# Building the stacked Q and K tiles through rows in DRAM instead of from SBUF to SBUF

**Trace summary.** One profiled execution on the slowest core, in us unless ns is written; L12 is line 12 of the kernel. 1 busy time (PEld: TensorE's weight loads), 2 busy tenths in 40 slices (PEclk: granted clock), 3 DMA queues, 4 the chain that ended last, 5 costly groups with the idle time before them and its releaser, 6 DMA issues.

```text
span 745.0 us, 16443 instructions
## 1 busy us (share of the span) xinstructions
PE 728.4 (98%) x6106; PEld 349.5 (47%) x6106; DVE 467.3 (63%) x936; ACT 597.7 (80%) x679; POOL 16.9 (2%) x21
## 2 busy tenths in 40 slices
PE   9899999999999999999999999999999999999995
PEld 5532333473334733356333753437333473333485
DVE  4533676468754787447774578555775468654876
ACT  3598798868998599976999679886889859999963
POOL 0000000000000000000000000000000000000000
PEclk9999999999999999999999999999999999999999
DMA  8996698236972389524793339923597027871001
GB/s 272 171 192 156 162 184 146 77 57 170 188 151 48 65 179 192 125 46 128 141 185 102 56 125 182 152 76 56 150 194 163 6 50 191 184 163 58 1 1 60
DMA packets 42195, 93.23 MB, mean 125 GB/s; under 512 B 10928, under 2 KB 23728, under 8 KB 38832
## 3 DMA queue, kind: packets, MB, share of 16 engines
q1 hardware_dynamic: 42032, 92.52, 56.8%
q10 hardware_dynamic: 128, 0.26, 0.3%
HBM read 38.21 MB, written 4.19 MB: 57 GB/s over the span
## 4 chain that ended last, share of the span: by engine, by line
issue 95%; PE 3%; DVE 1%; POOL 0%; POOLq 0%
PE slot L405 1%; PE bank L427 1%; PE slot L427 1%; POOL rstd L289 0%; DVE ctx_s L947 0%; DVE ctx_s L1099 0%; DVE ctx_s L1110 0%; POOLq L291 0%; PE bank L358 0%; POOLq L289 0%; DVE flag L1297 0%; POOL minus_half L284 0%; DVE small L1295 0%; POOLq L1391 0%
## 5 line engine op out<-in xcount | busy, mean ns | idle before, releaser
L791 ACT ACTIVATE probs<-slot 128x1024 f32<-128x1024 f32 x512 | 483.3, 1031 | 48.5 <-PE slot L381 45.9
L392 PE MATMUL bank<-probs,v_aug 128*32 128x512 f32 x2048 | 254.5, 597 | 0.1
L381 PE MATMUL slot<-q_stack,k_stack 64*128 64x512 f32 x1024 | 178.9, 438 | 5.6 <-ACT probs L791 3.6
L381 PEld LDWEIGHTS slot<-q_stack,k_stack 64*128 64x128 f32 x1024 | 82.8, 184 | 159.8 <-ACT probs L791 130.7
L392 PEld LDWEIGHTS bank<-probs,v_aug 128*32 128x32 f32 x2048 | 55.6, 109 | 97.0 <-issue 73.5
L405 PE MATMUL slot<-x_parts,w_sign 128*128 128x512 f32 x256 | 72.0, 414 | 0.0
L341 PE MATMUL bank<-wv,ctx_s 128*32 128x256 f32 x1024 | 67.6, 383 | 0.0
L802 ACT ACTIVATE hf<-slot,b_s,alpha 128x512 f32<-128x512 f32 x48 | 36.6, 776 | 30.6 <-DVE h_parts L1083 28.3
L405 PEld LDWEIGHTS slot<-x_parts,w_sign 128*128 128x128 f32 x256 | 45.8, 188 | 14.6 <-issue 7.4
L416 PEld LDWEIGHTS slot<-w_sign,h_parts 128*128 128x128 f32 x384 | 50.1, 188 | 4.9 <-DVE h_parts L1083 2.2
L416 PE MATMUL slot<-w_sign,h_parts 128*128 128x256 f32 x384 | 52.0, 283 | 0.0
(11 more groups left out here) (130 smaller groups left out, 588.6 us busy)
## 6 DMA issues: line engine op xcount, KB each, us to landing
k_stack<-k_split SPq DMA_DIRECT2D x200, 128.0 KB, 4.6
q_stack<-q_split SPq DMA_DIRECT2D x252, 64.0 KB, 2.8
stage<-in_mask SPq DMA_DIRECT2D x16, 512.0 KB, 4.5
xnT<-in_mask SPq DMA_DIRECT2D x16, 512.0 KB, 5.9
ctx_s<-in_ctx_t SPq DMA_DIRECT2D x7, 1024.0 KB, 4.9
k_stack<-k_split SPq DMA_DIRECT2D x112, 64.0 KB, 2.3
xn<-in_x SPq DMA_DIRECT2D x9, 512.0 KB, 3.5
y<-in_x SPq DMA_DIRECT2D x7, 512.0 KB, 4.7
```

The costliest lines, as they stand in the source:

```text
L381: done = nc.tensor.matmul(slot_of(e, last)[:, a * S:(a + 1) * S], k_stack[ROWS * a:ROWS * (a + 1), p, kc * P:(kc + 1) * P], q_stack[ROWS * ...
L392: last = nc.tensor.matmul(bank[g % 2][32 * h:32 * h + 32, :], v_aug[:, kc, g % 2, (g // 2) * GH + h, :], probs[:, e % 8, (h % 2) * S:(h % ...
L791: nc.scalar.activation(probs[:, e % 8, :], slot_of(e, last)[:], ACT.Exp, scale=SCALE).then_inc(exp_done, 1)
```

**Old kernel.**

| | before |
|---|---|
| median of 3 runs | 746.72 us (746.6 to 747.1) |
| profiled execution | 746.74 us, span 745.0 us |
| PE busy | 728.4 us (98%) |
| ACT busy | 597.7 us (80%) |
| DVE busy | 467.3 us (63%) |
| mean granted TensorE clock | 0.998 |
| DMA moved | 93.23 MB; main queue 56.8% of 16 engines' span |
| HBM read, written | 38.21 MB, 4.19 MB |
| `k_stack<-k_split` transfers | 200 of 128 KB, 112 of 64 KB |
| `q_stack<-q_split` transfers | 252 of 64 KB |

**Reference program.**

```python
def layernorm(x): return (x - mean(x)) / sqrt(var(x) + 1e-5)
def attention(hs, ctx, mask):                      # hs 8x512x256, ctx 8x1024x256
    q, k, v = heads(hs @ Wq.T + bq), heads(ctx @ Wk.T + bk), heads(ctx @ Wv.T + bv)
    scores = einsum('bhnd,bhtd->bhnt', q, k) / sqrt(16) + mask[:, None]
    return merge(softmax(scores) @ v) @ Wo.T + bo
def ffn(x):                                        # 256 -> 1024 -> 256
    bw1, bw2 = (mean(abs(w), axis=1, keepdims=True) * sign(w) for w in (w1, w2))
    return gelu(x @ bw1.T + b1) @ bw2.T + b2
x = x + attention(layernorm(x), ctx, mask)
x = x + ffn(layernorm(x))
```

**Modification.** Apart from the first stack of the first batch, which is built as before, each batch's `q_split` and `k_split` are written whole into two DRAM arrays, each part twice, so that the rows of one group's stack (each channel four times) lie next to one another there. A stack is then read by one transfer of 128 partitions for K (two for group 0's halves) and one for Q. SyncE waits for the writes before it issues the reads. The order of a stack's 64 rows changes in the same way for Q and K. ScalarE now waits for the writes, and no longer for all stacks, before it overwrites the split tiles. In the first batch, all rows are written before the stack of group 1 is read.

```diff
-STACK = 16 * 16
-STACK_0 = 16 * 24
+STACK = 16 * 2
+STACK_0 = 16 * 3
+FIRST_STACK = 16 * 16
+ROWS_Q, ROWS_K = 16 * 2, 16 * 4
...
+        q_rows = nc.dram_tensor("q_rows", (P, 2, 2, CT, S), F32).ap()
+        k_rows = nc.dram_tensor("k_rows", (P, 2, 2, CT, T), F32).ap()
...
+            def write_q():
+                for copy in range(2):
+                    sp.dma_start(q_rows[:, :, copy, :, :], q_split[:]).then_inc(q_written, 16)
+
+            def write_k(at):
+                for copy in range(2):
+                    sp.dma_start(k_rows[:, copy, :, :, at], k_split[:, :, :, at]).then_inc(k_written, 16)
+
+            def stack_q(g):
+                sp.dma_start(q_stack[:, 2 * g:2 * g + 2, :].bitcast(F32),
+                             q_rows.rearrange("p a c t n -> (p a c) t n")[P * g:P * (g + 1), :, :]
+                             ).then_inc(stack_ready[g], 16)
+
+            def stack_k(g, at=slice(0, T)):
+                sp.dma_start(k_stack[:, 2 * g:2 * g + 2, at].bitcast(F32),
+                             k_rows.rearrange("p c a t n -> (p c a) t n")[P * g:P * (g + 1), :, at]
+                             ).then_inc(stack_ready[g], 16)
...
             sp.wait_ge(k_lo, 4)
-            stack_k(0)
+            first_k()
             sp.wait_ge(q_lo, 2)
-            stack_q(0, range(2))
+            first_q(range(2))
             load_x(1, xn, x_loaded)
-            stack(1)
-            stack(2)
+            write_k(slice(0, T))
+            write_q()
+            sp.wait_ge(k_written, ROWS_K // 2)
+            sp.wait_ge(q_written, ROWS_Q)
+            for g in range(1, NG):
+                stack(g)
             sp.wait_ge(v_ready, NV)
             load_ctx(1)
-            stack(3)
...
                 if not last:
+                    for g in range(NG):
+                        sp.wait_ge(stack_ready[g], stacked(g, n))
                     sp.wait_ge(q_lo, 2 * n + 4)
+                    write_q()
+                    sp.wait_ge(k_lo, 4 * n + 6)
+                    write_k(slice(0, S))
+                    sp.wait_ge(q_written, ROWS_Q * n + 2 * ROWS_Q)
                     stack_q(0)
-                    sp.wait_ge(k_lo, 4 * n + 6)
+                    sp.wait_ge(k_written, ROWS_K * n + ROWS_K)
                     stack_k(0, slice(0, S))
...
                     sp.wait_ge(k_lo, 4 * n + 8)
+                    write_k(slice(S, T))
+                    sp.wait_ge(k_written, ROWS_K * n + ROWS_K + ROWS_K // 2)
                     stack_k(0, slice(S, T))
...
-            def stacks_built(b):
-                for g in range(NG):
-                    act.wait_ge(stack_ready[g], stacked(g, b))
+            def rows_written(b):
+                if isinstance(b, int) and b == 0:
+                    act.wait_ge(stack_ready[0], FIRST_STACK)
+                act.wait_ge(k_written, ROWS_K * b + ROWS_K // 2)
+                act.wait_ge(q_written, ROWS_Q * b + ROWS_Q)
```

More of the change, by code:

```diff
@@ L103, in stacked @@
         def stacked(g, b):
-            return STACK_0 * b + STACK if g == 0 else STACK * b + STACK
+            return STACK_0 * b + FIRST_STACK if g == 0 else STACK * b + STACK
         def up_bank(m):
@@ L118, in layer @@
         stack_ready = [sem(f"stack_ready{g}") for g in range(NG)]
+        q_written, k_written = sem("q_written"), sem("k_written")
         mean_w_set, exponent_set, abs_ready, w2_used = sem("mean_w_set"), sem("exponent_set"), sem("abs_ready"), sem("w2_used")
@@ L157, in store, with first_q, first_k @@
                 sp.dma_start(out[b].rearrange("(m p) c -> p m c", p=P), xn2[:]).then_inc(xn2_free, 16)
-            def stack_q(g, rows=range(4)):
+            def first_q(rows):
                 for r in rows:
                     for odd in range(2):
[L162 to L166, removed]
+                        sp.dma_start(q_stack[ROWS * odd + DH * r:ROWS * odd + DH * (r + 1), 0:2, :].bitcast(F32),
+                                     q_split[DH * odd:DH * (odd + 1), r // 2, :, :]).then_inc(stack_ready[0], 16)
+            def first_k():
                 for r in range(4):
                     for odd in range(2):
-                        sp.dma_start(k_stack[ROWS * odd + DH * r:ROWS * odd + DH * (r + 1), 2 * g:2 * g + 2, at].bitcast(F32),
-                                     k_split[DH * (2 * g + odd):DH * (2 * g + odd + 1), r % 2, :, at]
-                                     ).then_inc(stack_ready[g], 16)
+                        sp.dma_start(k_stack[ROWS * odd + DH * r:ROWS * odd + DH * (r + 1), 0:2, :].bitcast(F32),
+                                     k_split[DH * odd:DH * (odd + 1), r % 2, :, :]).then_inc(stack_ready[0], 16)
+            def write_q():
[12 more added lines that the diff above has]
+                             ).then_inc(stack_ready[g], 16)
             def stack(g):
@@ L270, in _ @@
                     sp.wait_ge(q_lo, 2 * b + 2)
+                    write_k(slice(0, S))
+                    write_k(slice(S, T))
+                    write_q()
+                    sp.wait_ge(k_written, ROWS_K * b + ROWS_K // 2)
+                    sp.wait_ge(q_written, ROWS_Q * b + ROWS_Q)
                     stack_k(0, slice(0, S))
@@ L826, in iteration @@
                     exps(n, 4, 35, last)
-                    stacks_built(n)
+                    rows_written(n)
                     k_high(n + 1, 0, bank[0])
```

**After the run.** Run time went up by 2.7%.

With the change the kernel takes 767.65 us (median of 4 runs, 765.9 to 768.3), beside 746.79 us for the kernel before on the same chip: a ratio of 1.0269, 95% interval 1.0252 to 1.0286. The forecast of 773 us (757 to 796) holds the time.

A forecast was written before the change was run, and what follows sets the result against it. The prediction took TensorE to bound the kernel. To 746.7 us it added 17 for the first batch's stall, 2 for lower clock and later context, and 7 for later batches: 773 us, 80% range 757 to 796.

The forecast's parts named there:

- no gain to be had: Whole kernel: TensorE is busy 98% of the span and stacks arrive in time, so fewer, faster transfers can hardly save anything.
- The way to the other side: Small transfers hinder TensorE's SBUF reads and writes run beyond 300 GB/s: could end at 743 us; chance of faster 3%.
- the stall in batch 0: Score 16 needs group 1's stack at 43.3 us, it lands at 58 to 65: TensorE stalls 15 to 22 us.
- the step that gave each later batch 0 to 3 us: Edges between batches: 13.3 us must hold 14 to 16 us of transfers, seven times; about 7 us in all.
- the lower clock: After the first batch's stall: 2 us added for a lower clock and for a later context together.

**Why the prediction was right, and where its steps were not.**

The main cause: the change puts a bulk write in front of stacks that are wanted at once, and at two places the stack comes too late for a TensorE that is busy everywhere else. The first place is group 1's stack in batch 0, the second the edge from batch 0 to batch 1. It is shown by three times. The change took 767.65 us. With only the first batch's stacks built from SBUF to SBUF again (and the next context loaded where it was before) it took 757.78 us, and with the first two batches' stacks so built 747.14 us, as the kernel before does (746.99 us beside it; ratio 0.9997, 0.9981 to 1.0012).

- **Right: no gain to be had.** The prediction said that TensorE bounds the kernel and that the old stacks come in time. Even where the way through DRAM costs nothing (batches 2 to 7), it gave nothing back, though with all batches changed the main queue's share fell from 56.8% to 50.8% while it moved half as much again.
- **The way to the other side did not open.** The prediction left a small chance that the small transfers slow TensorE's reads of SBUF, and that the kernel gets faster without them. With batches 2 to 7 built through rows the mean score matmul took 438 ns and the mean value matmul 597 ns, both as before the change, and TensorE was busy for 728.6 us beside 728.4.
- **Right in mechanism, the term mis-sized: the stall in batch 0.** It was put at 15 to 22 us and entered the sum as 17, from rows written and read at 240 to 300 GB/s and group 1's stack landing at 58 to 65 us. The rows flowed at 420 GB/s, the reads could be issued at 45.7 us, and the score ran at 51.9 us: a stall of 8.0 us. The rate had been scaled from a stretch of 20 us with a DMA share of 0.41, which also held small stack transfers. A window of 4 us inside it, with loads of the residual and of masks and no stack transfer, shows 350 GB/s at a full share in the kernel before:

```profile
172.00:176.00 4.00, 4.00 (x48) 1.91 (x44) 2.94 (x3) 3.34 (x5) 0.00 (x0) 1.00 1.01 350
```

  With the rows written once, the reads could be issued 8.2 us earlier and the stall was 1.7 us, so the bytes written set most of it.
- **Wrong: the step that gave each later batch 0 to 3 us, seven times, about 7 us in all.** All edges between batches were taken as alike, from the one before batch 3. There the masks, the last rows of K and their completion had been put at 10 to 12 us; the rows took 6.9 us to complete, and batch 3 began with no wait. The edge before batch 1 is another: no feed-forward layer lies between the halves of K, so the rows of both, those of Q, the residual and two masks meet in a short stretch. The last rows took 13.0 us to complete, TensorE waited 6.8 us for K and 1.2 us for V, and the whole edge cost 10.6 us. With the rows written once, which halves the bytes written, the 6.8 us fell to 2.8 and the 1.2 us went. Issuing the same loads ahead of all rows gained nothing (768.84 us), but there SyncE, waiting in order for the first half's rows, issued the second half's 7.2 us after they were split (3.4 us in the changed kernel); so how much of the wait at this edge is bytes and how much SyncE's order is open. And the program waits for both halves of K at once, though the first eight scores use only the first.
- **Too low: the lower clock.** Two microseconds were set down for it and a late context together. In the traces of the two kernels TensorE is 11.0 us behind at 69.9 us (the same projection of K started at 58.9 us before). 0.5 us of that is a later start and 8.0 us the stall, which leaves 2.5 us; the second stall leaves 1.8 us in the same way (9.8 us further behind, of which 8.0 are waits): some 4.3 us for both. The context came in time.

The predicted sum, 17 + 2 + 7 = 26 us, stands against 20.8 us in the spans: 11.0 in batch 0 and 9.8 at the first edge. That the sum came so near is in part luck: the first stall was put 9 us too high, the one bad edge was missed, and the charge on edges that cost nothing stood in for it.

The Trainium skill bears on this. Its page "DMA: Bandwidth & Descriptors", section "Rules for kernel authors", advises to coalesce many small transfers into one large one. The trace agrees on the rate (164 GB/s for the small ones and 420 for the large ones, both at a full share), though the two differ in their path and in the number of partitions as well as in size, and no run separates these. The time grew by 2.7% all the same, as the rate of these transfers did not bound the kernel.

**What to carry to other kernels.**

A stage in front of a transfer is to be judged at every place where its result is wanted soonest, and the first batch and the first edge are places of their own: one steady edge does not stand for them. A stack that is loaded in two halves can be waited for in two halves, if its first users need only one (not run here). A detour that doubles the bytes at more than twice the rate can be free in a steady state with room and still lose at the start; mixing the two ways by batch costs nothing here, within about 1 us, but a gain needs a kernel that waits for its transfers. When one part of a change is undone, look at what else in the queue's order moves with it: here a context load behind small transfers cost 6.5 us (753.65 against 747.14 us).

**What the runs showed of the hardware.**

- Transfers of 1 to 2 MB from SBUF to DRAM ran at 420 to 422 GB/s at a share of 1.0; with the rows written once, the window from 30 to 34 us showed 434 at 1.02. Stretches of 64 and 128 KB transfers from SBUF to SBUF, each between 16 partitions and 16 partitions, showed 152 GB/s (first batch built so again) and 164 (kernel before) at 1.02. That the rates differ by a factor of 2.6 had not been expected; what of it is size, path or partitions was not separated. The page "DMA: Bandwidth & Descriptors" of the Trainium skill, section "Where 436 GB/s comes from", says that the side of HBM, at about 358 GB/s, binds transfers between HBM and SBUF, and calls a measured 425 GB/s near the rate of the fabric. The rates here are above the first and near the second, and the measurement decides.
- A stall of 8.0 us, in which TensorE stood idle from 43.9 to 51.9 us, cost 2.5 us more than itself: the granted clock went from 1.00 (2.4 GHz) through 0.74 in a window of 4 us to 0.50 (1.2 GHz), and 16 value matmuls took 3.64 us instead of 1.92. The page "TensorE: Matmul & The Clock Gate" of the Trainium skill, section "Part 1: The HAM clock gate", says that the array's clock is halved after too little work; the trace agrees.
- With 1.6 MB of loads issued ahead of 4.2 MB of writes instead of behind them, the last write before batch 1 was waited for until 114.7 us instead of 115.2. That write was issued 3.6 us later than without the exchange (105.8 instead of 102.1 us), and the DMA share was 0.45 from 104 to 108 us; so this is the sum of two shifts and not a property of the queue.
